# Attention block: where the output projection's scale, bias and residual are applied

**Profiler page.** How to read it: one execution, slowest core, us unless ns; L and a number is a source line. 1 busy time by engine, 2 the same in 40 slices (tenths; PEclk the granted TensorE clock), 3 DMA queues, 4 the chain that set the end, 5 groups by cost and what they waited for, 6 DMA issues and landing times.

```text
span 3472.8 us, 59983 instructions
## 1 busy us (share of the span) xinstructions
PE 3382.2 (97%) x23628; PEld 1413.0 (41%) x23628; DVE 2793.1 (80%) x2788; ACT 1952.7 (56%) x2315; POOL 2703.7 (78%) x1387
## 2 busy tenths in 40 slices
PE   3899999999999999999999999999999999999999
PEld 1434444444444444444344344344444444444443
DVE  7888888888788888888888888888888888887776
ACT  3555555555555555555555555655655555555554
POOL 0577887887887887887887877887888878877875
PEclk9999999999999999999999999999999999999999
DMA  3011222222222222222222222222222222221212
GB/s 117 21 46 52 57 67 68 57 67 67 57 64 71 57 61 74 57 58 72 62 58 69 64 59 66 66 60 61 64 66 59 66 67 57 67 68 44 59 53 92
DMA packets 232489, 218.83 MB, mean 63 GB/s; under 512 B 131728, under 2 KB 140048, under 8 KB 232208
## 3 DMA queue, kind: packets, MB, share of 16 engines
q1 hardware_dynamic: 232208, 214.99, 22.1%
HBM read 179.38 MB, written 35.00 MB: 62 GB/s over the span
## 4 chain that ended last, share of the span: by engine, by line
PE 92%; DVE 2%; SPq 1%; DMA 1%; ACT 1%; issue 1%; POOL 1%; DVEq 0%; POOLq 0%; ACTq 0%
PE pv L584 26%; PE side L482 10%; PE side L483 9%; PE side L484 9%; PE tile L527 9%; PE tile L568 6%; PE tile L572 6%; PE tile L570 6%; PE side L494 3%; PE side L496 3%; PE side L495 3%; PE tile L593 2%; DVE prob_all L1067 1%; DMA z_cols<-z_rows 1%; SPq L386 1%
## 5 line engine op out<-in xcount | busy, mean ns | idle before, releaser
L1212 POOL TENSOR_TENSOR key_sums_all<-key_sums_all,prob_all 128x1024 f32<-128x1024 f32 x765 | 1807.7, 2363 | 395.5 <-ACT prob_all L802 330.9
L802 ACT ACTIVATE prob_all<-prob_all,exp_bias 128x1024 f32<-128x1024 f32 x1024 | 1173.2, 1146 | 1136.2 <-DVE prob_all L1067 1119.8
L1051 DVE TENSOR_REDUCE neg_max<-tile 128x2 f32<-128x1024 f32 x1024 | 1245.2, 1222 | 574.0 <-PE tile L527 573.8
L1067 DVE TENSOR_TENSOR prob_all<-tile,shift 128x1024 f32<-128x1024 f32 x1024 | 1215.4, 1208 | 16.0 <-PE tile L572 7.8
L584 PE MATMUL pv<-prob_all,v 128*64 128x512 f32 x4096 | 936.4, 599 | 0.3 <-ACT o_raw L822 0.3
L584 PEld LDWEIGHTS pv<-prob_all,v 128*64 128x64 f32 x4096 | 270.7, 136 | 540.4 <-issue 529.2
L527 PE MATMUL tile<-k_hi,q_hi 64*128 64x512 f16 x2048 | 410.3, 398 | 17.9 <-DVE neg_max L1051 12.7
L568 PE MATMUL tile<-q_hi,k_hi 64*128 64x512 f16 x2048 | 389.2, 376 | 8.0 <-DVE prob_all L1067 8.0
L1209 POOL TENSOR_TENSOR key_sums_all<-prob_all 128x1024 f32<-128x1024 f32 x128 | 302.5, 2363 | 121.2 <-ACT prob_all L802 121.2
L482 PE MATMUL side<-h_hi,w_hi 128*128 128x512 f16 x1016 | 389.2, 383 | 1.8 <-DVE w_lo L1002 1.4
L570 PE MATMUL tile<-q_lo,k_hi 64*128 64x512 f16 x2048 | 389.0, 376 | 0.0
(11 more groups left out here) (119 smaller groups left out, 3232.4 us busy)
## 6 DMA issues: line engine op xcount, KB each, us to landing
shift<-neg_rows SPq DMA_DIRECT2D x256, 256.0 KB, 3.9
denom<-inverse_sums SPq DMA_DIRECT2D x256, 128.0 KB, 3.0
x_res<-in_x SPq DMA_DIRECT2D x120, 256.0 KB, 3.0
out_y<-y_tile SPq DMA_DIRECT2D x120, 256.0 KB, 4.1
x_norm<-in_x SPq DMA_DIRECT2D x58, 512.0 KB, 3.7
group_stats<-channel_stats SPq DMA_DIRECT2D x58, 96.0 KB
z_cols<-z_rows SPq DMA_DIRECT2D x256, 2.0 KB, 2.1
prob_all<-in_L_conv_qkv_w SPq DMA_DIRECT2D x3, 1024.0 KB, 13.2
```

Source lines behind the costliest of these rows:

```text
L802: act.activation(prob[u % SLOTS], prob[u % SLOTS], ACT.Exp, bias=exp_bias[:, 0:1], scale=SCALE).then_inc(s_exp, 1)
L1051: dve.tensor_reduce(neg_max[qh][:, :, j, kh], bank[:], AX_X, ALU.max, negate=True).then_inc(s_maxed, 1)
L1067: dve.tensor_tensor(prob[u % SLOTS], bank[:], shift[qh][:], ALU.add).then_inc(s_sub, 1)
L1212: pool.tensor_tensor(acc, acc, prob[u % SLOTS], ALU.add).then_inc(s_pool, 1)
```

**Starting point.**

| What | Value |
|---|---|
| Time, median of three runs | 3475.21 us |
| The profiled execution's own time | 3474.55 us |
| Its span in the trace | 3472.8 us |
| 2800 to 3300 us: TensorE / VectorE / ScalarE / GpSimd busy | 499.93 / 401.21 / 281.93 / 405.56 us |
| 400 to 3300 us: all waits of TensorE's that the trace names | 0.8 us |
| Output eviction by ScalarE, `y_tile<-side`, x120, median | 0.759 us |
| Residual add by GpSimd, `y_tile<-y_tile,x_res`, x120, median | 1.272 us |
| One scale-and-add by VectorE out of the side bank (`k_lo`) | 0.74 us |
| Granted TensorE clock, 3440 to 3455 us (of full speed) | 0.89 |

**Reference program.**

```python
h = group_norm(x, norm_w, norm_b)
qkv = einsum('oc,bcl->bol', qkv_w, h.reshape(B, C, L)) + qkv_b[None, :, None]
...
attn = softmax(einsum('bnqd,bnkd->bnqk', q, k) * scale, axis=-1)
h = einsum('bnqk,bnkd->bnqd', attn, v)
...
h = einsum('oc,bcl->bol', proj_w, h) + proj_b[None, :, None]
return h.reshape(B, C, H, W) + x
```

**Patch.** An output half leaves PSUM in one VectorE operation that scales by `row_scale` and adds the residual tile in place; ScalarE has already added the bias to that residual tile in SBUF. GpSimd's residual adds and the two `y_tile` buffers are gone; stores read `x_res`, and a residual load waits for the store of the same half before it. In `finish()`, SyncE's last residual load moves up behind `spread_maxima`, ScalarE adds both biases before `total_rows`, and VectorE's two evictions stand before the first and after the second shifted tile.

```diff
             def load_residual(o):
-                wait_passed(s_y, o.at(2, 2))
                 for qh in range(2):
+                    wait_passed(s_out[qh], o.at(16, 16))
                     sp.dma_start(x_res[qh][:], ...).then_inc(s_res[qh], 16)
...
             def finish():            # SyncE
                 store(LAST - 1 - PAIRS, 1)
                 spread_maxima(LAST, 1)
+                load_residual(LAST - PAIRS)
                 sum_columns(LAST - 1)
                 inverses_out(LAST - 1)
                 denominators(LAST - 1)
-                load_residual(LAST - PAIRS)
...
-            def projected(use, o, qh, bank=side[:]):          # ScalarE
-                r = 3 * CT + o.k % CT
-                act.wait_ge(s_side_full, use + 1)
-                act.wait_ge(s_out[qh], o.at(16, 16))
-                act.activation(y_tile[qh][:], bank, ACT.Identity, bias=bias[:, r : r + 1], scale=row_scale[:, r : r + 1]).then_inc(s_yproj, 1)
+            def residual_bias(o, qh):                         # ScalarE
+                r = 3 * CT + o.k % CT
+                act.wait_ge(s_res[qh], o.at(16, 16))
+                act.activation(x_res[qh][:], x_res[qh][:], ACT.Identity, bias=bias[:, r : r + 1]).then_inc(s_resbias, 1)
...
+                    if p >= 2 and proj:                       # ScalarE, before the period's last exponential
+                        residual_bias(t - PAIRS, p - 2)
...
             def finish():            # ScalarE
                 output(LAST - 1, 1)
-                side_evacuated(LAST, 5)
+                for qh in range(2):
+                    residual_bias(LAST - PAIRS, qh)
                 total_rows(LAST - 1, tiles[0])
...
+            def projected(use, o, qh):                        # VectorE
+                r = 3 * CT + o.k % CT
+                dve.wait_ge(s_side_full, use + 1)
+                dve.wait_ge(s_resbias, o.at(2, qh + 1))
+                dve.scalar_tensor_tensor(x_res[qh][:], side[:], row_scale[:, r : r + 1], x_res[qh][:], ALU.mult, ALU.add).then_inc(s_y, 1)
...
                     shifted(t, u + 3, tiles[1])
+                    if p >= 2 and proj:
+                        projected(side_number(t, 2 * p + 1), t - PAIRS, p - 2)
...
                 max_columns(LAST, 1)                          # VectorE, finish()
+                projected(side_number(LAST, 5), LAST - PAIRS, 0)
                 for u in range(2 * LT):
                     shifted(LAST, u, tiles[1 + u % 2])
+                    if u == 1:
+                        projected(side_number(LAST, 7), LAST - PAIRS, 1)
...
-            def add_residual(o, qh):                          # GpSimd
-                pool.wait_ge(s_yproj, o.at(2, qh + 1))
-                pool.wait_ge(s_res[qh], o.at(16, 16))
-                pool.tensor_tensor(y_tile[qh][:], y_tile[qh][:], x_res[qh][:], ALU.add).then_inc(s_y, 1)
```

More of the change, by code:

```diff
@@ L105, in build_attention_block @@
         x_res = [sb(f"x_res{i}", [P, HALF]) for i in range(2)]
-        y_tile = [sb(f"y_tile{i}", [P, HALF]) for i in range(2)]
         q_rest = sb("q_rest", [P, HALF])
@@ L179, in group_home @@
             first = 12 * MEMBERS * (m.k % 2)
-            return (x_res[0], x_res[1], y_tile[0])[m.k // 2][:, first : first + 12 * MEMBERS]
+            return (x_res[0], x_res[1], z_rows)[m.k // 2][:, first : first + 12 * MEMBERS]
         rows = key_sums_all[:, 0:2].rearrange("p i h l -> p (i h l)").rearrange("p (r c) -> p r c", r=4)
@@ L227, in build_attention_block @@
         s_res = sems("s_res")
-        s_yproj = sem("s_yproj")
+        s_resbias = sem("s_resbias")
         s_y = sem("s_y")
@@ L408, in store @@
                 wait_passed(s_y, o.at(2, 2 + qh + 1))
-                sp.dma_start(out_tiles[ds(o.at(1), 1), :, qh * HALF : (qh + 1) * HALF].rearrange("a p l -> p (a l)"), y_tile[qh][:]).then_inc(s_out[qh], 16)
+                sp.dma_start(out_tiles[ds(o.at(1), 1), :, qh * HALF : (qh + 1) * HALF].rearrange("a p l -> p (a l)"), x_res[qh][:]).then_inc(s_out[qh], 16)
             spread_maxima(Step(None, 0), 0)
@@ L503, in side_read @@
                 elif group in (O0, O1):
-                    pe.wait_ge(s_yproj, target.at(2, group - O0 + 1))
+                    pe.wait_ge(s_y, target.at(2, 2 + group - O0 + 1))
                 else:
@@ L864, in side_evacuated @@
                     target, group = side_groups(t)[k]
-                    if group >= O0:
-                        projected(side_number(t, k), target, group - O0)
-                    else:
+                    if group < O0:
                         side_out(side_number(t, k), target, group)
@@ L900, in finish @@
                     exponentials(LAST, 2 * b + 1)
-                    if b == 0:
-                        side_evacuated(LAST, 7)
                 for qh in range(2):
@@ L1234, in pair @@
                         normed_low(t - 1 + AHEAD, x_norm[:])
[L1235 to L1238, removed]
                     for u in range(4 * p, 4 * p + 4):
@@ L1250, in finish @@
             def finish():
-                add_residual(LAST - 1 - PAIRS, 1)
                 for u in range(13):
                     add_keys(LAST, u)
-                for qh in range(2):
-                    add_residual(LAST - PAIRS, qh)
             steps(pool, pair, finish)
```

**Outcome.** Change in run time: +0.28%.

The changed kernel takes 3483.96 us (median of 10 runs, 3481.6 to 3487.15); the kernel before, beside it, 3474.49 us. The ratio is 1.0028, 95% interval 1.002 to 1.0036: it is slower, by 9.5 us (by the interval, 6.9 to 12.5 us). The profiled execution took 3483.47 us, with a span of 3481.7 us against 3472.8.

A forecast was written before the change was run, and what follows sets the result against it. TensorE was taken to bound the kernel (busy 97% of the span), GpSimd the closing stretch; 3475.2 + 6.8 (closing wait) + 1.0 (clock and step before) = 3483.0 us, range 3478.0 to 3487.0.

The forecast's parts named there:

- The steps: Repeated steps: TensorE stays the bound, 499.93 of 500 us busy; VectorE's 120 added operations of about 0.74 us cause no new wait.
- the last step but one: The step ahead of the closing stretch: it may lose 0.5 us.
- The closing wait: Closing stretch: ScalarE and VectorE wait for the last residual load, delaying VectorE's first shift from 3411.35 to about 3418.1, 6.8 us.
- the landing of the load: Closing stretch: the last residual load lands about 3.0 us after its issue, near 3416.7 us.
- The issue: Closing stretch: SyncE issues the last residual load only behind the spread of the last maxima, whose issues end at 3413.6 us.
- Bias (0.71) and eviction (0.75): Closing stretch, between the load's landing and VectorE's first shift: ScalarE's bias takes 0.7 us, VectorE's eviction 0.74 us.
- The way to end otherwise: Closing stretch: residual lands nearer 3414, load issued earlier or quicker, leaving about 3479 us, within 0.2% (chance of that band 0.33).
- The clock behind the wait: Closing stretch: TensorE, idle some 6 us, may come back at a lower clock, priced at 0 to 2 us.
- The way to the end: After the closing wait: GpSimd's key sums carry the stretch, TensorE sits 3.40 us until the last, the delay goes through.

**Why the prediction was right.**

**The main cause.** The kernel became 9.5 us slower (ratio 1.0028) because in the last step ScalarE and VectorE must finish the previous image's last residual before they go on with the chain of shifts, exponentials and key sums that ends the kernel, while SyncE issues the load of that residual only behind the spread of the last maxima. With that load moved one place up in SyncE's program, and all else as changed, the kernel took 3472.21 us against 3472.42 before the change. With the wait alone put into the kernel before (the load issued behind the maxima, and ScalarE made to wait for it), it took 3482.29 us. So the wait is enough to bring the loss about, and without it none is left that the runs can measure: the interval around the moved load reaches from 2.4 us less than before the change to 4.2 us more.

**The steps, forecast to be unchanged: right.** The argument was that TensorE bounds them (499.93 of 500 us busy) and that the new operations fall where VectorE waits for TensorE. TensorE stayed at 500.00 of 500 us, a step stayed at 52.38 us as a rule, and VectorE's waits for score tiles gave up 174.5 us while waits of 95.7 us for the side product and the added operations took that time. The forecast allowed half a microsecond for the last step but one; it lost none: from its copy of the key sums to the next key totals (TensorE's sums over the keys, from which the closing stretch is counted) it took 48.06 us before, 48.11 after.

**The closing wait, forecast at 6.8 us: the mechanism held, the size was 8.10 us.** The mis-sized term is the landing of the load. It was priced at 3.0 us, the median of all 120 residual loads, and here it landed 4.9 us after its issue, close behind the two transfers of row shifts, of 256 KB each, which took 4.2 us themselves. With the load moved up, clear of them, it landed after 2.9 us. In two other kernels that issue it behind the row shifts it landed after 4.0 us (TensorE kept busy in the wait) and 4.2 us (the wait alone); no run shows that the row shifts are what holds it up. The issue, forecast 4.5 us behind the key totals, came 4.0 us behind them, which gave part of that back. Bias (0.71) and eviction (0.75) were as priced. The way to end otherwise, a load that lands early enough to leave about 3479 us, did not come about: it needed a landing 4.9 us behind the key totals, the forecast had 7.6, and it was 8.9.

**The clock behind the wait, forecast at 0 to 2 us (the sum has 1.0 for it and the step before together): GpSimd's second key add came 2.76 us later, outside that band.** No row stood behind the price. TensorE was idle for 8.06 us, and the side product behind it ran at the granted clock 0.50, which is 1.2 of the 2.4 GHz: 5.3 us, and not 2.6. GpSimd's second key add waited for that: from the product's start to that add it was 8.77 us, where it had been 6.05. When TensorE was kept busy through the wait with products that nobody reads, the clock stayed at 1.00, the product took 2.7 us and that way 6.03 us.

The Trainium skill has this in "TensorE: Matmul & The Clock Gate", section "What's actually happening": an idle array goes back to the lower of its two clocks and returns to the higher one only after a time of being busy. The traces agree: after the idle time a product of 512 columns follows the last by 0.43 us at first, and by 0.22 us later.

**The way to the end, forecast without loss or gain: right.** From GpSimd's second key add to the last key totals the traces show 25.52 us before and 25.52 us after. GpSimd adds without a pause there, so no delay is caught up, and TensorE waits 3.4 us for it in both. A further 1.01 us was lost at those key totals, where the products were slow for longer. The forecast had nothing for it. It was there also when TensorE had been kept busy before (1.21 us) and with the wait alone (0.93), and not when the load stood further up, in one traced execution of each; what decides it stays open, since no run here isolates it.

**The sum.** Forecast 6.8 + 1.0 = 7.8 us on top of 3475.2, so 3483.0 us; measured 3483.96 us, 9.5 us above the kernel before. The traces show 8.10 + 2.76 + 1.01 = 11.87 us of closing stretch, so the terms were together 4.1 us too small, and added to 3475.2 the traced pieces would have given 3487.1 us, just past the end of the stated range, 3487.0. The mechanism was right; that the time came within 1 us is in part luck. The second step, 3.0 us longer in the traced execution of the kernel before, takes 3.0 us off the difference of the two traced spans. The timed difference is known only to 6.9 to 12.5 us, which holds 11.85 as well as 9.5: whether the kernel loses less than its traced closing stretch was not settled.

**What to carry to other kernels.**

Work moved between engines was free here in the steps, where the bounding engine never waits for it, but the loop's written-out last step has another bound: follow the chain there by itself, and look for the first load that an in-order engine must now wait for. When a transfer's result is needed earlier than before, move its issue by as much: here one line in SyncE's program was worth the whole loss, as far as the runs can tell. The Trainium skill's "DMA: Bandwidth & Descriptors", section "Rules for kernel authors", gives this advice for overlapping a DMA with compute: issue it early and wait on its semaphore late. The traces agree: with the load ahead of the maxima, ScalarE's wait for it fell from 11.65 to 0.32 us.

A wait of TensorE's can cost more than its length: behind 8.1 us of waiting the next side product took 5.3 us and not 2.6.

**What the runs showed of the hardware.**

The same 256 KB load landed 2.9 us after its issue when it was issued ahead of the row shifts, and 4.9, 4.0 and 4.2 us, in three kernels, when it was issued right behind them (0.9, 0.9 and 1.7 us after the first of the two, of 256 KB each); the median over all 120 issues, 3.0 us, hides that. What makes the difference was not isolated.

The lower clock behind the wait was kept away with products whose result is unused: from the start of the next side product to GpSimd's second key add it was 6.03 us, and 8.77 us without them. But the closing stretch, which had lost 11.85 us, became only 2.85 us shorter by that, where the load's place gave back all of it.
